# Graph layer with a mixture of experts: who weighs and adds the third set's kept results

## What was changed

GpSimd takes over the third set: after its last kept gather it waits for the set's `x1` rows and gathered rows, multiplies all 12 gathered blocks (6 blocks, two results each, 256 features: 3072 elements in each of 125 partitions) by their weights in one instruction, in place, and adds the two halves to the sums in two instructions of 1536 elements each. VectorE no longer runs its 12 steps for that set, and SyncE stores the set when GpSimd's second sum has signalled.

```diff
             def store_sums(s):
-                sp.wait_ge(s_combined[s.index], 2 * (s.z - s.a))
+                sp.wait_ge(s_combined[s.index], 2 * (s.z - s.a) if s.index < 2 else 1)
...
+            def combine_third():
+                s = SETS[2]
+                pool.wait_ge(s_sums[2], 32 * len(s.chunks))
+                pool.wait_ge(s_kept[2], 32 * (s.z - s.a))
+                n = s.z - s.a
+                sums = acc_places[0:P, 0:n, :]
+                rows = acc_places[0:P, n:3 * n, :].rearrange("p (b j) d -> p b j d", j=2)
+                by = wts[:, :, s.a:s.z].rearrange("p j b -> p b j").unsqueeze(3).to_broadcast([P, n, 2, D])
+                pool.tensor_tensor(rows, rows, by, ALU.mult).then_inc(s_weighed, 1)
+                for j in range(2):
+                    pool.wait_ge(s_weighed, j + 1)
+                    pool.tensor_tensor(sums, sums, rows[:, :, j, :], ALU.add).then_inc((s_weighed, s_combined[2])[j], 1)
...
             gather_kept(SETS[2])
+            combine_third()
 
             for s in SETS[:STILL]:
                 pool.wait_ge(s_out[s.index], 32 * len(s.chunks))
...
-            combined = (step for s in SETS[:STILL] for step in combine(s))
+            combined = (step for s in SETS[:STILL - 1] for step in combine(s))
...
                 if i == 0:
-                    combine_some(2 * BLOCKS - sum(COMBINE_AT.values()))
+                    combine_some(2 * SECOND - sum(COMBINE_AT.values()))
```

More of the change, by code:

```diff
@@ L366, in gnn_moe_layer @@
         s_over = sem("s_over")
+        s_weighed = sem("s_weighed")
         pre, main = EdgeSems(sem, "pre", NR), EdgeSems(sem, "main", NR)
```

## The computation

```python
x = x + gnn(layernorm(x), src, dst, edge_weight, weight, bias)   # 3125 nodes, 256 features, 53125 edges
xf = layernorm(x)
top_w, top_i = top_k(xf @ Wg + bg, 2)            # 2 of 8 experts for each node
top_w = softmax(top_w)
for e in range(8):                               # 256 -> 1024 -> 256
    h = gelu(xf @ W1[e] + b1[e])
    out = out + w_dense[:, e:e + 1] * (h @ W2[e] + b2[e])
return x + out
```

## Where the time went without the edit

| what | value |
|---|---|
| time, median of 3 runs | 835.49 us (835.12 to 837.65) |
| the profiled execution: own time / span | 836.56 us / 834.5 us |
| busy: PE, DVE, ACT, POOL | 708.3, 508.2, 364.6, 579.1 us |
| PE busy from 700 to 726 us / from 726 to 740 us | 21.52 of 26 us / 14.00 of 14 us |
| PE busy from 740 to 800 us | 59.90 of 60 us |
| DMA share from 700 to 726 / 780 to 800 / 800 to 815 us | 0.73 / 0.72 / 0.33 |
| indirect gather of rows of `xn_d` into `G`: issue to landing, median | 3.8 us |

### One profiled run, no edit

One profiled execution on the slowest core, in us unless ns is written; L12 is line 12 of the kernel. 1 busy time (PEld: TensorE's weight loads), 2 busy tenths in 40 slices (PEclk: granted clock), 3 DMA queues, 4 the chain that ended last, 5 costly groups with the idle time before them and its releaser, 6 DMA issues.

```text
span 834.5 us, 15564 instructions
## 1 busy us (share of the span) xinstructions
PE 708.3 (85%) x5265; PEld 696.4 (83%) x5265; DVE 508.2 (61%) x1457; ACT 364.6 (44%) x662; POOL 579.1 (69%) x555
## 2 busy tenths in 40 slices
PE   0069999962997998986999999999999997899990
PEld 0069998962997998986999999999999897899990
DVE  5677633433344586774337878754667798858870
ACT  4735001110342354543343645635556664567770
POOL 5677777776777777777777788777777746053353
PEclk9999999995897998988899999999999999999996
DMA  9999964993788668874888799967776874848742
GB/s 237 346 319 293 297 171 138 282 267 117 216 261 246 184 196 271 252 243 132 229 247 282 233 274 276 285 199 238 239 249 212 274 239 138 274 95 248 211 94 25
DMA packets 114704, 188.36 MB, mean 226 GB/s; under 512 B 14458, under 2 KB 86589, under 8 KB 114496
## 3 DMA queue, kind: packets, MB, share of 16 engines
q0 software_dynamic: 27168, 69.05, 28.4%
q1 hardware_dynamic: 54796, 67.31, 27.3%
q10 hardware_dynamic: 32660, 50.99, 19.7%
HBM read 134.28 MB, written 53.01 MB: 224 GB/s over the span
## 4 chain that ended last, share of the span: by engine, by line
PE 48%; DMA 14%; DVE 11%; issue 10%; POOL 10%; POOLq 2%; ACT 2%; DVEq 1%; SPq 0%; ACTq 0%
PE ps_agg L944 19%; PE ps_o L1091 12%; PE ps_h L1076 11%; DMA result<-osw,add_i 6%; DMA G<-xn_d,src_t 5%; POOL G L655 5%; POOL y_d L669 3%; DMA x_sb<-in_x 2%; PE ps_m L1003 2%; PE ps_g L1012 1%; PE ps_y L1062 1%; DVE w_lo L1381 1%; PE ps_y L1003 1%; DVE raw_bn L1227 1%; DVE h_lo L1614 1%
## 5 line engine op out<-in xcount | busy, mean ns | idle before, releaser
L655 POOL DMA_INDIRECT G<-xn_d,src_t x392 | 409.4, 1044 | 121.6 <-issue 90.2
L944 PEld LDWEIGHTS ps_agg<-S,G 128*128 128x128 f32 x1664 | 250.4, 238 | 29.2 <-issue 23.3
L944 PE MATMUL ps_agg<-S,G 128*128 128x48 f32 x1664 | 252.2, 318 | 26.3 <-DMA G<-xn_d,src_t 15.0
L862 ACT ACTIVATE hf<-ps_h,b_t 128x256 f32<-128x256 f32 x264 | 110.4, 469 | 220.6 <-PE ps_h L1076 210.5
L1076 PE MATMUL ps_h<-y_hi,w_hi 128*128 128x256 f32 x528 | 151.6, 287 | 1.8 <-DVE y_lo L1608 1.6
L1076 PE MATMUL ps_h<-y_hi,w_lo 128*128 128x256 f32 x528 | 148.5, 281 | 0.0
L1076 PE MATMUL ps_h<-y_lo,w_hi 128*128 128x256 f32 x528 | 148.0, 280 | 0.0
L1614 DVE TENSOR_TENSOR h_lo<-hf,h_hi 128x512 fp32r<-128x512 f32 x132 | 91.3, 698 | 83.1 <-ACT h_hi L865 81.2
L1381 DVE TENSOR_TENSOR w_lo<-w_raw,w_hi 128x1024 fp32r<-128x1024 f32 x104 | 124.9, 1225 | 0.8 <-ACT w_hi L818 0.4
L1091 PE MATMUL ps_o<-w_hi,h_hi 128*128 128x256 f32 x528 | 117.2, 305 | 2.5 <-DVE ost L1618 2.5
L1344 DVE TENSOR_TENSOR S<-iota_w,rel_t 128x192 f32<-128x192 f32 x104 | 36.7, 358 | 121.0 <-PE ps_agg L944 109.6
(11 more groups left out here) (215 smaller groups left out, 655.2 us busy)
## 6 DMA issues: line engine op xcount, KB each, us to landing
w_raw<-in_L_ffn_W ACTq DMA_DIRECT2D x48, 1024.0 KB, 6.6
y_d<-fill SPq DMA_DIRECT2D x30, 388.5 KB, 7.2
yg<-y_d SPq DMA_DIRECT2D x35, 259.0 KB
y_d<-fill SPq DMA_DIRECT2D x32, 259.0 KB, 10.2
G<-xn_d,src_t POOLq DMA_INDIRECT x392, 3.8
y_d<-fill SPq DMA_DIRECT2D x48, 129.5 KB, 7.3
w_raw<-in_L_ffn_W SPq DMA_DIRECT2D x4, 1024.0 KB, 13.2
r_d<-ost SPq DMA_DIRECT2D x12, 256.0 KB
```

The source lines that it names most:

```text
L655: pool.indirect_dma_start(G[:, k, :], None, xn_d, bass.IndirectOffsetOnAxis(src_t[:, n, c:c + 1], 0)).then_inc(main.gathered[n % NR], 16)
L862: nc.scalar.activation(hf[:, j % 2, m, :], ps_h[:, j % 2, m * T:(m + 1) * T], ACT.Gelu, bias=b1_t[:, e * KH + c:e * KH + c + 1]).then_inc( ...
L944: return nc.tensor.matmul(ps_agg[:, k // GT % 2, m * WIN:(m + 1) * WIN], G[:, k, m * 128:(m + 1) * 128], S[:, k, :], start=start, stop=stop)
```

## Timing with the edit

Run time went up by 0.78%.

The changed kernel takes 842.71 us (median of 12 runs, 835.0 to 846.65) against 834.89 us before (median of 12 runs, 831.64 to 838.02): the ratio is given as 1.0078, with a 95% interval of 1.0055 to 1.0101. (The quotient of the two medians, 1.0094, lies within that interval.) The profiled execution of after is the longest of its twelve runs, 846.65 us with a span of 844.9 us, so its distance to the profiled execution of before (10.4 us in the span) is more than the typical 6.5 us that the ratio gives.

What follows compares the result with a forecast made beforehand. Bound by GpSimd's serial accumulating adds, which start once the third set is stored: 711.0 us plus 13.5 plus 1 for hand-overs gives 725.5, stored at 731.5, 5.6 us later than before; forecast 841.0 us, between 835.5 and 845.5.

Steps and rivals of the forecast that it cites:

- GpSimd's serial run of adds sets the end, so a late start comes through in full: Ten tiles at the end: adds start at 725.9 us once the third set is stored; delay there delays the end nearly equally.
- The product starts when the last kept gather lands, at 711.0 us: Start of GpSimd's weighing of the third set: last gather issued at 707.2 us, landing about 3.8 us later.
- 6144 elements take about 13.5 us, twice the price of a copy for the second operand: GpSimd's third-set products and sums: up to 2.4 ns an element against a copy's 1.2, so 7.4 to 14.7 us.
- The store lands 6.0 us after the sums, as now, so at 731.5 us: Third set's store: sums end at 725.5 us, store and landing take 6.0 us, 5.6 us later than before.
- VectorE's relief lets TensorE go earlier, but its tiles are not what the adds wait for: TensorE at 700 to 726 us: goes earlier as VectorE loses 4.8 us of work, without gain for the adds.

## Review

### Why the prediction came out as it did

The prediction was 841.0 us (835.5 to 845.5), slower with a chance of 0.7; measured are 842.71 us and a ratio of 1.0078 (1.0055 to 1.0101). The main cause of the loss is the one that it named: GpSimd needs 12.6 us for the third set's product and sums (5.52 + 7.06 us), where VectorE did the same in 4.8 us. The third set's store, on which the start of the accumulating adds hangs, goes out 7.9 to 9.0 us later in the two traces of the changed kernel, counted from the start of VectorE's last eight steps for the second set. With only half of that GpSimd work (one of each node's two kept results left out) the kernel took 835.81 us, 0.9991 times the kernel before, so the length of this work makes the loss. With no GpSimd work at all, but the third set's store held up 9.3 us by three tiny transfers, the kernel before took 841.90 us, 1.0070 times its time, so a late store can cost as much; that run weighed the last tile 4.6 us later too, and does not show what the store costs alone.

- *GpSimd's serial run of adds sets the end, so a late start comes through in full.* It held in one trace of the changed kernel: 108.6 us from the start of the adds to the end, as before; the last tile was ready at 823.16 us, and the adds of the tile before it were sent only from 823.98 us on. It is no rule: in another trace of the changed kernel the adds began 7.7 us later than before, counted as above, and 2.5 us came back (106.1 us from there to the end), and with the store held up by transfers 5.6 of 13.1 us came back.
- *The product starts when the last kept gather lands, at 711.0 us.* Roughly in one trace of the changed kernel, 711.84 us, and not in the other, 715.06 us. The price in it, 3.8 us from the issue of the last gather to its landing, was that of another gather and too small: the product came 6.0 and 7.1 us after the issue. In the first of the two the gather had been issued 1.4 us earlier than before, so that 711.0 was nearly met by luck. Before, VectorE came to the third set only at 715.0 us, so a late landing cost nothing there.
- *6144 elements take about 13.5 us, twice the price of a copy for the second operand.* It held: measured are 12.6 and 13.4 us in those two traces, 2.3 to 2.4 ns an element for the sums, 1.8 to 2.0 for the product. The Trainium skill, GPSIMD Engine Reference, section 3.1, gives 4497 ns for an addition of 2048 elements, 2.2 ns each. The sums agree with that; the product, whose weight is read with step zero, was cheaper.
- *The store lands 6.0 us after the sums, as now, so at 731.5 us.* This step failed in one trace of the changed kernel: there the adds began at 736.33 us. VectorE's eight steps for the second set, which run at the same time, took 14.69 us instead of 3.25, the second set's stores went out at 725.21 us, and the third set's queued behind them until 727.47 us and took 8.9 us to land. In the other trace the product began when those steps were nearly done, nothing queued, and the store landed in 5.8 us. Where the product was made to wait for those steps nothing queued either, and yet the store took 8.2 us; what sets the landing stays open. Counted as above, the adds began 7.7 to 11.8 us later and not 5.6. That the forecast is only 1.7 us off is therefore in part luck: in some executions a part of the delay came back.
- *VectorE's relief lets TensorE go earlier, but its tiles are not what the adds wait for.* The first half failed outright. VectorE lost its 4.8 us of work and was held for longer than that: between 711 and 725 us it ran 7 instructions instead of 30, and TensorE was busy 8.10 us instead of 11.50. The tiles came later and not earlier, the last one by 4.8 and 8.0 us in the two traces. The second half held: the copies were released by the landing of the adds before. But it held narrowly. Before, the last tile could have been some 1.4 us later at no cost (GpSimd waited 2.20 us with this tile in hand, of which 0.79 us is its usual pause). So late tiles alone would have cost some 3 to 7 us, by an estimate from these figures, had the store been on time.

A rival to the main cause was that GpSimd's instructions hold VectorE. Keeping the hold off the second set, by a wait of GpSimd's product, gave 840.55 us (ratio 1.0062, 1.0033 to 1.0091), which the runs don't tell apart from the changed kernel, and the adds still began 10.4 us later than before, counted from VectorE's last steps of the second set. So the hold on the second set is at most a part of the loss. The hold on VectorE's steps for the tiles was still there in that run (the last tile came 6.3 us later), and what it is worth beside the late store was not measured.

### What to carry to other kernels

Before work is moved to an engine that looks idle, see whether its idle time is a wait on the very thing that the work feeds. GpSimd was idle 17.3 us because it waited for this store, so the 12.6 us there were not free: they replaced 4.8 us of VectorE's on the same path. The tiles had hardly more room: they, too, came later, as VectorE was held. And where GpSimd gets an elementwise instruction with two operands, count its whole length as possibly lost for VectorE as well, and look at what VectorE does beside it.

### What the runs showed of the hardware

- A VectorE step with two operands in SBUF that meets a GpSimd product or sum waits for the end of that whole instruction. Steps of 0.48 us took 5.58, 3.66 and 3.63 us beside a product of 5.52 and two sums of 3.5 us, one step for each. Cut into twelve instructions, the same GpSimd work let eight VectorE steps through in 6.40 us instead of 14.69, at the price of 16.2 us of GpSimd time instead of 12.6. The Trainium skill, GPSIMD Engine Reference, section 1 (Specifications), says that GpSimd shares its SBUF interfaces with VectorE and contends with VectorE instructions that have two SBUF inputs; the traces agree.
- Not only steps that read two tiles are held: beside the same work in instructions of 512 elements, two VectorE products of one SBUF tile with a column of weights took 2.69 us instead of 0.62.
- VectorE's sum of a PSUM tile and a bias took its normal 0.68 us beside a GpSimd sum (at 725.14 us in one trace of the changed kernel), while the subtractions of two SBUF operands around it took 3.83 and 3.35 us instead of 0.69.
- The hold alone can cost more than the whole change: unneeded GpSimd work of the same size, put into the kernel before where nobody waits for its result, made the kernel 1.0157 times as long (1.0110 to 1.0205). Of VectorE's twenty steps the first eight took 14.60 us instead of 3.25; the adds began 9.7 us later and the last tile was weighed 13.1 us later.
